# A one-core transformer layer: GpSimd's remainder splits set behind the first norm, three groups of weights at other addresses, and a drain in another order

## The chip, the cores and the metric

The kernel runs on one core of a Trainium2 chip. The metric is the device time of one execution in microseconds (us). Five instruction queues matter: TensorE (PE, with its weight loads shown apart as PEld), VectorE (DVE), ScalarE (ACT), GpSimd (POOL) and SyncE (SP, which issues most DMAs). They run side by side and wait for each other by semaphores.

## The reference, cut to what matters

```python
h = base_weight.T[x] + lora_A[x] @ lora_B                  # 16 x 128 tokens, 256 wide
n = layernorm(h)                                           # "first norm"
q, k, v, g = n @ Wq, n @ Wk, n @ Wv, n @ Wg                # 256, 256, 512, 512 wide
gk = log_sigmoid(n @ gk_w1 @ gk_w2 + gk_b2) / 16           # decays, cumulated in chunks of 64
o = gated_linear_attention(q, k, v, gk)                    # 4 heads
o = o / rms(o) * g_norm_w * silu(g)
h = h + o @ Wo
m = layernorm(h)                                           # "second norm"
# 8 experts; expert e takes 16 positions of every one of the 16 sequences, 256 tokens
h = h + (silu(m @ w1[e]) * (m @ w3[e])) @ w2[e]            # 704 wide inside
```

## The kernel before

**Numbers in two parts.** Each fp32 operand of a large product is held as a high part (rounded to `float32r` by a copy, on ACT) and a low part, which is the remainder (original minus high, a subtraction on DVE or POOL). A product is three matmuls: high by high, high by low, low by high (`split_mm`, L1159 to L1161; `down`, L1463, L1464, L1466). In a matmul one operand is the stationary one, which is loaded first (PEld), and the other streams through ("moving"). The names in a row of PE stand in no fixed order for the two.

**Attention: 8 steps.** The 16 sequences are taken in pairs, `NP` = 8. Step `i` works on four pairs at once: `en` = i+1 enters (LoRA, first norm), `fw` = i goes forward (q, k, v, gates, decays), `bk` = i-1 goes back (values, head norm, gate, transposes), `cc` = i-2 closes (output projection, second norm). After the last step comes the drain, written out by hand on each engine for L = pair 7 and M = pair 6. Each engine has its own list of instructions in program order, and only the code's order and the semaphores set what runs when.

**Inside a step, the names that matter here.** PE begins a step with four transposes of `xn` (L1312), for which it waits on `xn_done` and on `olo_done`; then output projection, scores, rank-16 products, `gates`, `values`, q and k (24 matmuls, 256 columns of tokens moving, weights stationary), v and gate (12 + 6 + 6 matmuls, tokens stationary, 512 columns of weights moving). DVE's list in a step ends with `first_aggr`, `gated`, `first_normed` (L845, two `TENSOR_SCALAR` 128x256 from SBUF to SBUF that write `xn`), `gated_qk` (`qg`, `kg`), and `o_low` for the two halves (`o_lo`). POOL does the small arithmetic of the norms (`veps`, `rstd`, `ms`, `rr`), issues the gathers of the embedding rows for pair i+2 (steps 0 to 5 only, L450), and in steps 3 to 7 one `split_first` each: the remainder of chunk i-3 of expert 0's weights, `e_lo<-raw,e_hi`, a 128x512 and a 128x256 subtraction that read and write SBUF (L462, L466). ACT makes the high part of the same chunk before, in `split_high`. Chunk 5 is done in the drain.

**Experts: 8 in a row.** For each expert PE runs, for six chunks of the 704 inner columns, `up` (twelve matmuls a chunk, six in the last: weights `e_hi`/`e_lo` stationary, `x2_hi`/`x2_lo` moving, 256 columns) and `down` of an earlier chunk (six matmuls, four in the last chunk: `h_hi`/`h_lo`, which lie in the buffers `o_hi`/`o_lo`, stationary, the columns of w2 in `e_hi`/`e_lo` moving, 256 columns). That is 66 and 34 matmuls an expert.

**Addresses.** SBUF tensors lie one behind the other in the order of their `sb(...)` lines. Counted from those lines, in bytes within a partition and taken modulo 256: `x_hi`, `x_lo`, `x2_hi`, `x2_lo`, `wo_hi` and `wo_lo` begin at 128 (their slices too); `wa_hi`, `wa_lo`, `o_hi`, `o_lo` and `e_hi` at 192; `e_lo` at 64; the w2 columns, `PAD` = 16 elements behind w13, at 0 in `e_hi` and at 128 in `e_lo`.

Of the kernel before, what the change touches and what calls it, by code (L numbers as in the profile page):

```python
# [17 lines left out]
B, S, D = 16, 128, 256  # L18
VOCAB, RANK = 8000, 16
H, DV, CHUNK = 4, 128, 64  # L20
DK = D // H
NV = H * DV
GATE_NORM, EPS = 16.0, 1e-5
E, F = 8, 704
P = 128
# [15 lines left out]
RAW = W13 + FC * D  # L41
PAD = 16
BLK = 32
# [24 lines left out]
def layer_kernel(nc, ids, table, w_attn, w_o, low_rank, g_norm, w13, w2,  # L68
# [5 lines left out]
    with ctx:  # L74
# [7 lines left out]


        ident = sb("ident", [P, P])
        mask = sb("mask", [P, P])
# [19 lines left out]
        half_line = sb("half_line", [P, 16])  # L105
        wa_hi = sb("wa_hi", [P, KT, WCOLS - RANK], f32r)
        wa_lo = sb("wa_lo", [P, KT, WCOLS - RANK], f32r)
        o_hi = sb("o_hi", [P, 2, H, P], f32r)
        o_lo = sb("o_lo", [P, 2, H, P], f32r)
        e_hi = sb("e_hi", [P, RAW + 2 * PAD], f32r)  # L110
        e_lo = sb("e_lo", [P, RAW + 2 * PAD], f32r)
        raw = [sb(f"raw{s}", [P, RAW]) for s in range(2)]
# [158 lines left out]


        def chunk13(c):
            return (c * C13, C13 if c < FC - 1 else T13)
# [4 lines left out]
        def split2(c):  # L279

            return slice(W13 + PAD + c * D, W13 + PAD + (c + 1) * D) if isinstance(c, int) else bass.ds(c * D + (W13 + PAD), D)

# [142 lines left out]
        def _(pool):  # L425
# [78 lines left out]
            def step(i):  # L504
                en, bk, cc = i + 1, i - 1, i - 2
                if i == 0:

                    pool.wait_ge(wa_v_in, 16)
                    pool.wait_ge(wa_g_in, 16)
                if i + 2 < NP:  # L510
                    gather(i + 2)

                if first_chunk(i - 1):
                    split_first(i - 3)
                if on(cc):
                    second_rstd(cc)
                if on(bk):
                    head_scales(bk, 0)
                    head_scales(bk, 1)
                if on(en):  # L520
                    first_rstd(en)
# [3 lines left out]

            split_first(FC - 1)
            for t in range(2):
                head_scales(NP - 1, t)
            wait_apart(pool, mv2_done, NP - 1, pool_passed)
            second_minus_mean(NP - 2)  # L530
# [17 lines left out]
        def _(act):  # L548
# [104 lines left out]
            def step(i):  # L653
# [18 lines left out]
                if opened(fw):  # L672
                    act.wait_ge(wa_v_in, 16)
                    copy(wa_hi[:, :, WQKG - RANK:], wa_raw[:, :, WQKG:]).then_inc(wa_hi_done, 1)
                    act.wait_ge(wa_g_in, 16)
                    copy(wa_hi[:, :, WQK - RANK:WQKG - RANK], wa_raw[:, :, WQK:WQKG]).then_inc(wa_hi_done, 1)
                log_sigmoid(fw)
# [10 lines left out]
                if late(fw):  # L688
                    decays(fw)
                    square(bk, 1)  # L690
                    v_copy(fw, 0)
                    second_normed(cc)
                    v_copy(fw, 1)
                    x2_high(cc)
                    table_set(TABLE_SILU)
                    split_high(i)
                    return
# [23 lines left out]
            o_high(M, 0)  # L721
            square(L, 0)
            square(L, 1)
            silu(L, 0)
# [67 lines left out]
        def _(dve):  # L792
# [22 lines left out]

            def wa_low(part, cols):
                dve.wait_ge(wa_hi_done, part)
                own = slice(cols.start - RANK, cols.stop - RANK)
                nc.vector.tensor_tensor(wa_lo[:, :, own], wa_raw[:, :, cols],  # L819
                                        wa_hi[:, :, own].bitcast(f32), ALU.subtract).then_inc(wa_lo_done, 1)  # L820
# [107 lines left out]

            def second_norm(j):
                need(dve, mv2_done, j)  # L930
                wait_apart(dve, h2_done, j + 1, dve_passed)
                norm_stats(h2, 0, stats2, bn2_done)
                need(dve, shift2_done, j)
                norm_aggr(j, stats2, mv2, bn2_done, mv2_done, rstd2_done, xn2_done)
# [41 lines left out]

            wa_low(1, slice(RANK, WQK))
            open_lr_low(0)
# [25 lines left out]
            def step(i):  # L1004
# [14 lines left out]
                if opened(fw):  # L1019
                    wa_low(2, slice(WQKG, WCOLS))  # L1020
                    wa_low(3, slice(WQK, WQKG))
                    first_residual(en)
# [7 lines left out]
                if on(cc):  # L1030
                    second_residual(cc)
                    second_norm(cc)
                if isinstance(i, int) and i == 1:
# [39 lines left out]
            gated(L, 1)  # L1073
            o_low(L, 0)
            o_low(L, 1)
            second_residual(M)
            second_norm(M)

            def close_h2(t):
                dve.wait_ge(closing["wo"], t + 1)  # L1080
                nc.vector.tensor_tensor(Hres[:, 2 * L + t, 0:D], Hres[:, 2 * L + t, 0:D], close_wo[t][:, t * D:(t + 1) * D],
                                        ALU.add).then_inc(of(t, closing["h2"], h2_done), 1)

            close_h2(0)
            one_bn(stats, 0, 2 * L, closing["h2"], 1, closing["bn"])
            close_h2(1)
# [65 lines left out]
        def _(pe):  # L1152
            mm = nc.tensor.matmul

            def split_mm(out, w_pairs, x_pairs):
# [6 lines left out]
                return last  # L1162

            COL_Q, COL_K, COL_G, COL_V = 0, D, 2 * D, 2 * D + NV

# [243 lines left out]
            L, M = NP - 1, NP - 2  # L1409
            scores(L)  # L1410
            xt2(M - 1)
            o_transpose(M, 0)
            values(L, 0)
# [130 lines left out]
```

## Time and profile before

| | |
|---|---|
| median of 3 runs | 263.26 us (263.23 to 263.36) |
| the profiled execution's own time | 263.36 us |
| its span, first to last instruction | 261.6 us (1.8 us lie around it) |
| granted TensorE clock over the span | 1.00 |
| PE, DVE, ACT, POOL busy | 93%, 74%, 71%, 47% |
| attention steps 0 to 7 | 0 to 145 us |
| drain | 145 to 165.8 us |
| experts | 165.8 us to the last result at 259.4 us |

A granted clock of 1.00 is the upper of the two levels, 2.4 GHz. Matmuls overlap, and the duration that a row gives for one is longer than the distance to the next; what a run of matmuls costs is read from the start of its first and the start of what follows. A number in square brackets in a row of the timeline is the idle time of the engine ahead of it, and who ended it.

### The profile page before, as it was taken

Reading aid. Unit: us, or ns where it says so; the run is one execution under the profiler, and the core shown is the slowest. Engines: PE = TensorE matmul, PEld = TensorE weight load, DVE = VectorE, ACT = ScalarE, POOL = GpSimd, SP = SyncE. Lnnn points to the kernel's source line nnn. Section 1 sums busy time; section 2 is a strip of 40 time slices with the busy share of each in tenths; the row PEclk is TensorE's granted clock in tenths of the full one; section 3 lists DMA queues with packets and bytes.
Section 4 is the critical chain, followed back from the end, with each engine's and each line's share of the span. In section 5 each row is a group of like instructions: output and inputs, shape, how many; then the busy total and the mean of one; then the engine's idle time right before and its main releaser. Section 6 shows DMA issues by size and latency. Waiting matters only on the chain. (4 is left out here: it accounts for less than half of the span.)

```text
span 261.6 us, 5914 instructions
## 1 busy us (share of the span) xinstructions
PE 244.4 (93%) x1912; PEld 227.0 (87%) x1912; DVE 193.0 (74%) x446; ACT 187.0 (71%) x388; POOL 123.5 (47%) x150
## 2 busy tenths in 40 slices
PE   5699997999999999989989988999999999999994
PEld 5586886988989989879879777899999999999994
DVE  5648898897887978978977786566676667677653
ACT  2466877697796885956956864888787788778741
POOL 3424335174480761803804340276666767676500
PEclk9999999999999999999999999999999999999999
DMA  4697265103120121001001001694849595650211
GB/s 124 96 330 284 45 244 142 41 4 43 43 36 8 43 43 40 2 0 43 0 0 43 0 1 44 213 353 120 295 141 335 178 322 183 239 203 0 84 40 40
DMA packets 11673, 29.06 MB, mean 111 GB/s; under 512 B 1408, under 2 KB 6272, under 8 KB 11648
## 3 DMA queue, kind: packets, MB, share of 16 engines
q1 hardware_dynamic: 10880, 26.51, 29.4%
q0 software_dynamic: 768, 2.23, 5.1%
q8 instruction: 15, 0.25, 0.4%
q14 instruction: 10, 0.08, 0.1%
HBM read 24.54 MB, written 4.19 MB: 110 GB/s over the span
## 5 line engine op out<-in xcount | busy, mean ns | idle before, releaser
L539 POOL TENSOR_TENSOR e_lo<-raw,e_hi 128x512 fp32r<-128x512 f32 (+1 forms) x42 | 54.8, 1312 | 29.8 <-ACT e_hi L550 29.6
L1159 PE MATMUL bank<-x_hi,e_hi 128*128 128x256 f32 x176 | 48.7, 277 | 0.1
L1161 PE MATMUL bank<-x_hi,e_lo 128*128 128x256 f32 x176 | 48.6, 276 | 0.0
L1160 PE MATMUL bank<-x_lo,e_hi 128*128 128x256 f32 x176 | 48.6, 276 | 0.0
L550 ACT ACTIVATE e_hi<-raw 128x512 fp32r<-128x512 f32 (+2 forms) x96 | 47.2, 498 | 0.0
L1123 DVE TENSOR_TENSOR bank<-am,bank 128x256 f32<-128x256 f32 (+1 forms) x48 | 20.6, 429 | 24.9 <-ACT am L772 23.1
L550 ACT ACTIVATE o_hi<-bank 128x256 fp32r<-128x256 f32 (+1 forms) x64 | 28.0, 437 | 7.7 <-DVE bank L1123 4.5
L1159 PEld LDWEIGHTS bank<-x_hi,e_hi 128*128 128x128 f32 x176 | 33.0, 188 | 0.3 <-DVE x_lo L1095 0.3
L1161 PEld LDWEIGHTS bank<-x_hi,e_lo 128*128 128x128 f32 x176 | 33.0, 188 | 0.0
L1160 PEld LDWEIGHTS bank<-x_lo,e_hi 128*128 128x128 f32 x176 | 33.0, 188 | 0.0
L772 ACT ACTIVATE am<-bank 128x256 f32<-128x256 f32 (+1 forms) x48 | 18.3, 382 | 17.2 <-PE bank L1161 16.7
L1463 PE MATMUL bank<-e_hi,o_hi 128*128 128x256 f32 x96 | 26.6, 281 | 0.7 <-DVE o_hi L1131 0.7
L1159 PE MATMUL bank<-wa_hi,x_hi 128*128 128x512 f32 x64 | 26.6, 416 | 0.6 <-DVE wa_lo L819 0.4
L1464 PE MATMUL bank<-e_lo,o_hi 128*128 128x256 f32 x96 | 26.5, 280 | 0.0
L1161 PE MATMUL bank<-wa_hi,x_lo 128*128 128x512 f32 x64 | 25.2, 394 | 0.0
L1160 PE MATMUL bank<-wa_lo,x_hi 128*128 128x512 f32 x64 | 25.1, 393 | 0.0
L553 ACT ACT_TABLE_LOAD x18 | 23.1, 1283 | 1.1 <-PEq L1534 0.8
L450 POOL DMA_INDIRECT Hres<-table,ids_ok x16 | 16.8, 1047 | 14.2 <-DMA raw<-w_attn 7.7
L1466 PE MATMUL bank<-e_hi,o_lo 128*128 128x256 f32 x80 | 22.4, 280 | 0.0
L481 POOL TENSOR_SCALAR veps<-mv 128x2 f32<-128x2 f32 x6 | 1.2, 193 | 44.8 <-DVE mv L840 44.8
L1131 DVE TENSOR_TENSOR o_lo<-bank,o_hi 128x256 fp32r<-128x256 f32 x40 | 17.0, 425 | 5.7 <-ACT o_hi L550 2.3
L872 DVE SCALAR_TENSOR_TENSOR og<-bank,rr,sg 128x128 f32<-128x128 f32 x64 | 18.0, 344 | 2.0 <-POOL rr L494 1.9
(131 smaller groups left out, 690.1 us busy)
## 6 DMA issues: line engine op xcount, KB each, us to landing
raw<-w SPq DMA_DIRECT2D x16, 768.0 KB, 5.6
raw<-w SPq DMA_DIRECT2D x8, 640.0 KB, 4.6
sg<-scratch SPq DMA_DIRECT2D x8, 256.0 KB, 4.6
scratch<-h SPq DMA_DIRECT2D x14, 128.0 KB
out<-v_sb SPq DMA_DIRECT2D x7, 256.0 KB, 4.1
raw<-w_attn SPq DMA_DIRECT2D x2, 512.0 KB, 6.2
raw<-w_attn SPq DMA_DIRECT2D x1, 528.0 KB, 4.8
raw<-w_o SPq DMA_DIRECT2D x1, 512.0 KB, 3.9
```

The costliest lines, as they stand in the source:

```text
L539: nc.gpsimd.tensor_tensor(e_lo[:, a:a + n], raw[1 - s][:, a:a + n], e_hi[:, a:a + n].bitcast(f32), ALU.subtract).then_inc(w13_lo_done, 1)
L550: return nc.scalar.activation(dst, src, ACT.Copy)
L553: act.add_instruction(mybir.InstLoadActFuncSet(name=nc.get_next_instruction_name(), engine=mybir.EngineType.Activation, act_func_set_id=n))
L772: nc.scalar.activation(s_act[0:r, w:w + ET], gu_ps[c % 3][0:r, 0:ET], ACT.Silu).then_inc(act_done, 1)
L872: last = nc.vector.scalar_tensor_tensor(og[:, t, cols], o_bank(j, t)[:, cols], rr[:, t, h:h + 1], sg[:, t, cols], ALU.mult, ALU.mult)
L1123: nc.vector.tensor_tensor(product(c), s_act[0:r, w:w + ET], up, ALU.mult).then_inc(mul_done, 1)
L1159: mm(out, wh, xh, start=k == 0, stop=False)
L1160: mm(out, wh, xl, start=False, stop=False)
L1161: last = mm(out, wl, xh, start=False, stop=k == n - 1)
L1463: mm(y, h_hi[:, h], e_hi[:, a:a + D], start=c == 0, stop=False)
L1464: last = mm(y, h_hi[:, h], e_lo[:, a:a + D], start=False, stop=c == FC - 1)
L1466: last = mm(y, h_lo[:, h], e_hi[:, a:a + D], start=False, stop=False)
```

## The change

It has four parts that can be told apart.

1. **POOL in the steps.** `split_first` in steps 3 to 7 waits for `xn_done` to reach i+1, that is until DVE's `first_normed` of step i-1 is done. In the drain, `split_first(5)` stands behind both `head_scales` of pair 7.
2. **Addresses.** `wa_hi` and `wa_lo` get 64 more columns, and the columns of gate and v begin 32 elements (128 bytes) later. The w2 columns lie 48 elements behind w13 instead of 16, in tensors that are 32 elements longer. Modulo 256, v's and gate's columns go from 192 to 64, `e_lo` from 64 to 192, the w2 columns from 0 (`e_hi`) and 128 (`e_lo`) to 128 and 128; the others keep their remainder. Taken as stationary minus moving, modulo 256: v and gate go from 192 to 64; down from 192 (with `e_hi`) and 64 (with `e_lo`) to 64 and 64; up from 64 and 192 to 64 and 64; q, k and the output projection stay at 64.
3. **ACT and PE around the drain's start.** The table load for Silu moves from behind `x2_high` to ahead of `second_normed` in the last step, and the copy of chunk 5's high part moves behind `square(L, 0)`. PE transposes pair M's first half ahead of `xt2(M - 1)`.
4. **DVE at the drain's end.** `second_residual(M)` moves ahead of `o_low(L, 1)`, and `second_norm` is cut in two (`second_stats`, `second_aggr`) with `close_h2(0)` between.

```diff
-PAD = 16
+PAD2, PADW = 48, 32
...
-        wa_hi = sb("wa_hi", [P, KT, WCOLS - RANK], f32r)
-        wa_lo = sb("wa_lo", [P, KT, WCOLS - RANK], f32r)
+        wa_hi = sb("wa_hi", [P, KT, WCOLS - RANK + 2 * PADW], f32r)
+        wa_lo = sb("wa_lo", [P, KT, WCOLS - RANK + 2 * PADW], f32r)
...
-        e_hi = sb("e_hi", [P, RAW + 2 * PAD], f32r)
-        e_lo = sb("e_lo", [P, RAW + 2 * PAD], f32r)
+        e_hi = sb("e_hi", [P, RAW + 64], f32r)
+        e_lo = sb("e_lo", [P, RAW + 64], f32r)
...
+        COL_Q, COL_K, COL_G, COL_V = 0, D, 2 * D + PADW, 2 * D + PADW + NV
...
-            return slice(W13 + PAD + c * D, W13 + PAD + (c + 1) * D) if isinstance(c, int) else bass.ds(c * D + (W13 + PAD), D)
+            return slice(W13 + PAD2 + c * D, W13 + PAD2 + (c + 1) * D) if isinstance(c, int) else bass.ds(c * D + (W13 + PAD2), D)
...
                 if first_chunk(i - 1):
+                    pool.wait_ge(xn_done, i + 1)
                     split_first(i - 3)
...
+            for t in range(2):
+                head_scales(NP - 1, t)
             split_first(FC - 1)
-            for t in range(2):
-                head_scales(NP - 1, t)
...
-                    copy(wa_hi[:, :, WQKG - RANK:], wa_raw[:, :, WQKG:]).then_inc(wa_hi_done, 1)
+                    copy(wa_hi[:, :, COL_V:COL_V + NV], wa_raw[:, :, WQKG:]).then_inc(wa_hi_done, 1)
...
                     v_copy(fw, 0)
+                    table_set(TABLE_SILU)
                     second_normed(cc)
                     v_copy(fw, 1)
                     x2_high(cc)
-                    table_set(TABLE_SILU)
-                    split_high(i)
                     return
...
             o_high(M, 0)
             square(L, 0)
+            split_high(L)
             square(L, 1)
...
-            def second_norm(j):
+            def second_stats(j):
                 need(dve, mv2_done, j)
                 wait_apart(dve, h2_done, j + 1, dve_passed)
                 norm_stats(h2, 0, stats2, bn2_done)
+
+            def second_aggr(j):
                 need(dve, shift2_done, j)
                 norm_aggr(j, stats2, mv2, bn2_done, mv2_done, rstd2_done, xn2_done)
...
             o_low(L, 0)
+            second_residual(M)
             o_low(L, 1)
-            second_residual(M)
-            second_norm(M)
...
+            second_stats(M)
             close_h2(0)
+            second_aggr(M)
...
             scores(L)
+            o_transpose(M, 0)
             xt2(M - 1)
-            o_transpose(M, 0)
```

Three places of the order. First, POOL in step 6, after the norm's small arithmetic of step 5 (`e_lo<-raw0,e_hi` is the remainder split). Before:

```order
L499 TENSOR_SCALAR veps<-mv 128x2 [waits rstd_done,mv_done]
L502 TENSOR_TENSOR rstd<-veps,minus_half 128x2 [waits xn_done,veps_done]
L462 TENSOR_TENSOR e_lo<-raw0,e_hi 128x512 [waits w13_hi_done]
L466 TENSOR_TENSOR e_lo<-raw0,e_hi 128x256 [waits w2_hi_done]
L481 TENSOR_SCALAR veps2<-mv2 128x2 [waits mv2_done,rstd2_done,shift2_done]
L475 TENSOR_SCALAR minus_mean2<-mv2 128x2
```

With the change:

```order
L503 TENSOR_SCALAR veps<-mv 128x2 [waits rstd_done,mv_done]
L506 TENSOR_TENSOR rstd<-veps,minus_half 128x2 [waits xn_done,veps_done]
L466 TENSOR_TENSOR e_lo<-raw0,e_hi 128x512 [waits w13_hi_done,xn_done]
L470 TENSOR_TENSOR e_lo<-raw0,e_hi 128x256 [waits w2_hi_done]
L485 TENSOR_SCALAR veps2<-mv2 128x2 [waits mv2_done,rstd2_done,shift2_done]
L479 TENSOR_SCALAR minus_mean2<-mv2 128x2
```

Nothing has moved in the list, but the first split now waits for `xn_done` as well.

Second, ACT from the last step into the drain (`x_hi<-bank 128x2x8x32` is `x2_high`, `o_hi<-bank` is `o_high(M, 0)`, `sq` are the squares of pair L, `e_hi<-raw` is the high part of chunk 5). Before:

```order
L550 ACTIVATE v_sb<-bank 128x512
L597 ACTIVATE xn<-h,shift,rstd 128x256 x2
L550 ACTIVATE v_sb<-bank 128x512
L550 ACTIVATE x_hi<-bank 128x2x8x32
L553 ACT_TABLE_LOAD
L550 ACTIVATE e_hi<-raw 128x256 x2
L550 ACTIVATE o_hi<-bank 128x512
L569 ACTIVATE sq<-bank 128x512 x2
L587 ACTIVATE sg<-bank 128x512
```

With the change:

```order
L555 ACTIVATE v_sb<-bank 128x512
L558 ACT_TABLE_LOAD
L602 ACTIVATE xn<-h,shift,rstd 128x256 x2
L555 ACTIVATE v_sb<-bank 128x512
L555 ACTIVATE x_hi<-bank 128x2x8x32
L555 ACTIVATE o_hi<-bank 128x512
L574 ACTIVATE sq<-bank 128x512
L555 ACTIVATE e_hi<-raw 128x256 x2
L574 ACTIVATE sq<-bank 128x512
```

The table load stands three places earlier, and `o_hi` and the first `sq` are no longer behind the table load and the two copies of weights.

Third, DVE in the drain, from `gated(L, 0)` on (`h<-Hres,bank` is `second_residual(M)`, `Hres<-Hres,bank` is `close_h2`, the first `BN_STATS` and `BN_AGGR` pair is pair M's second norm). Before:

```order
L872 SCALAR_TENSOR_TENSOR og<-bank,rr,sg 128x128 x4
L878 TENSOR_TENSOR o_lo<-bank,o_hi 128x512
L872 SCALAR_TENSOR_TENSOR og<-bank,rr,sg 128x128 x4
L878 TENSOR_TENSOR o_lo<-bank,o_hi 128x512 x2
L926 TENSOR_TENSOR h<-Hres,bank 128x512
L832 BN_STATS stats<-h 128x6 x2
L840 BN_AGGR mv<-stats 128x2 x2
L1081 TENSOR_TENSOR Hres<-Hres,bank 128x256
L965 BN_STATS stats<-Hres 128x6
L1081 TENSOR_TENSOR Hres<-Hres,bank 128x256
L969 BN_AGGR mv<-stats 128x2
```

With the change:

```order
L877 SCALAR_TENSOR_TENSOR og<-bank,rr,sg 128x128 x4
L883 TENSOR_TENSOR o_lo<-bank,o_hi 128x512
L877 SCALAR_TENSOR_TENSOR og<-bank,rr,sg 128x128 x4
L883 TENSOR_TENSOR o_lo<-bank,o_hi 128x512
L931 TENSOR_TENSOR h<-Hres,bank 128x512
L883 TENSOR_TENSOR o_lo<-bank,o_hi 128x512
L837 BN_STATS stats<-h 128x6 x2
L1088 TENSOR_TENSOR Hres<-Hres,bank 128x256
L845 BN_AGGR mv<-stats 128x2 x2
L972 BN_STATS stats<-Hres 128x6
L1088 TENSOR_TENSOR Hres<-Hres,bank 128x256
```

`h<-Hres,bank` stands ahead of the last `o_lo`, and one `Hres<-Hres,bank` between pair M's statistics and their aggregation.

## Rows read from the trace of the kernel before

**Rows 1.** Busy time by stretch: loop, then experts (busy us per engine, clock, DMA).

```profile
44.00:140.00 96.00, 93.00 (x712) 83.87 (x711) 80.34 (x176) 73.51 (x127) 42.86 (x67) 1.00 0.12 26
...
166.00:262.00 96.00, 92.24 (x800) 91.83 (x799) 60.85 (x154) 69.06 (x181) 54.83 (x42) 1.00 0.53 184
```

**Rows 2.** Timeline of PE, first transposes of two steps (start, duration, idle before).

```profile
94.81 0.60 PE L1312 MATMUL bank<-ident,xn 128*128 128x128 f32 x4
...
113.53 0.63 PE L1312 MATMUL bank<-ident,xn 128*128 128x128 f32 x4 [1.25 <-DVE o_lo L878]
```

**Rows 3.** Timeline of DVE, same two steps.

```profile
92.02 0.79 DVE L845 TENSOR_SCALAR xn<-Hres,mv,rstd 128x256 f32 x2
...
109.46 2.12 DVE L845 TENSOR_SCALAR xn<-Hres,mv,rstd 128x256 f32 x2
...
112.71 1.27 DVE L878 TENSOR_TENSOR o_lo<-bank,o_hi 128x512 fp32r<-128x512 f32 x2
```

**Rows 4.** Timeline of POOL, same two steps.

```profile
94.52 1.30 POOL L462 TENSOR_TENSOR e_lo<-raw,e_hi 128x512 fp32r<-128x512 f32 x1
...
109.40 1.29 POOL L462 TENSOR_TENSOR e_lo<-raw,e_hi 128x512 fp32r<-128x512 f32 x1
```

**Rows 5.** Groups by line and shape: up, down (busy us, mean ns).

```profile
L1159 PE MATMUL bank<-x_hi,e_hi 128*128 128x256 f32 x176 | 48.7, 277 | 0.1
...
L1463 PE MATMUL bank<-e_hi,o_hi 128*128 128x256 f32 x96 | 26.6, 281 | 0.7 <-DVE o_hi L1131 0.7
```

**Rows 6.** Timeline of PE: first matmuls of successive runs.

```profile
63.70 0.28 PE L1159 MATMUL bank<-wo_hi,o_hi 128*128 128x256 f32 x1
...
64.95 0.28 PE L1161 MATMUL bank<-wo_hi,o_lo 128*128 128x256 f32 x1
...
70.42 0.39 PE L1159 MATMUL bank<-wa_hi,x_hi 128*128 128x512 f32 x1
...
73.17 0.60 PE L1202 MATMUL bank<-ident,xn 128*128 128x128 f32 x4
...
85.07 0.29 PE L1159 MATMUL bank<-x_hi,wa_hi 128*128 128x256 f32 x1
...
87.91 0.40 PE L1159 MATMUL bank<-wa_hi,x_hi 128*128 128x512 f32 x1
...
182.24 0.28 PE L1159 MATMUL bank<-x_hi,e_hi 128*128 128x256 f32 x1
...
183.60 0.28 PE L1463 MATMUL bank<-e_hi,o_hi 128*128 128x256 f32 x1
...
184.31 0.28 PE L1159 MATMUL bank<-x_hi,e_hi 128*128 128x256 f32 x1
```

**Rows 7.** Timeline of ACT in the drain.

```profile
146.85 0.60 ACT L550 ACTIVATE x_hi<-bank 128x512 fp32r<-128x512 f32 x1 [0.99 <-PE bank L1202]
147.47 1.28 ACT L553 ACT_TABLE_LOAD   x1
...
149.87 0.59 ACT L569 ACTIVATE sq<-bank 128x512 f32<-128x512 f32 x1
```

**Rows 8.** Timeline of DVE in the drain.

```profile
150.49 0.69 DVE L863 TENSOR_REDUCE ss<-sq 128x4 f32<-128x512 f32 x1 [1.28 <-ACT sq L569]
...
154.32 1.12 DVE L872 SCALAR_TENSOR_TENSOR og<-bank,rr,sg 128x128 f32<-128x128 f32 x4
...
158.26 0.69 DVE L878 TENSOR_TENSOR o_lo<-bank,o_hi 128x512 fp32r<-128x512 f32 x1 [2.09 <-ACT o_hi L550]
158.87 0.68 DVE L926 TENSOR_TENSOR h<-Hres,bank 128x512 f32<-128x512 f32 x1
...
160.73 0.25 DVE L840 BATCH_NORM_AGGREGATE mv<-stats 128x2 f32<-128x6 f32 x2 [0.28 <-DVE stats L832]
```

**Rows 9.** Timeline of PE in the drain.

```profile
155.50 0.66 PE L1253 MATMUL bank<-ident,og 128*128 128x128 f32 x4 [0.78 <-DVE og L872]
...
165.82 0.39 PE L1159 MATMUL bank<-x_hi,e_hi 128*128 128x256 f32 x1
```

More of the change, by code:

```diff
@@ L524, in _ @@
                 step(i)
-            split_first(FC - 1)
             for t in range(2):
                 head_scales(NP - 1, t)
+            split_first(FC - 1)
             wait_apart(pool, mv2_done, NP - 1, pool_passed)
@@ L673, in step @@
                     act.wait_ge(wa_v_in, 16)
-                    copy(wa_hi[:, :, WQKG - RANK:], wa_raw[:, :, WQKG:]).then_inc(wa_hi_done, 1)
+                    copy(wa_hi[:, :, COL_V:COL_V + NV], wa_raw[:, :, WQKG:]).then_inc(wa_hi_done, 1)
                     act.wait_ge(wa_g_in, 16)
-                    copy(wa_hi[:, :, WQK - RANK:WQKG - RANK], wa_raw[:, :, WQK:WQKG]).then_inc(wa_hi_done, 1)
+                    copy(wa_hi[:, :, COL_G:COL_G + NV], wa_raw[:, :, WQK:WQKG]).then_inc(wa_hi_done, 1)
                 log_sigmoid(fw)
@@ L814, in _, with wa_low @@
             wo_scaled, wo_hi_done = sem("wo_scaled"), sem("wo_hi_done")
-            def wa_low(part, cols):
+            def wa_low(part, cols, at):
                 dve.wait_ge(wa_hi_done, part)
-                own = slice(cols.start - RANK, cols.stop - RANK)
+                own = slice(at, at + cols.stop - cols.start)
                 nc.vector.tensor_tensor(wa_lo[:, :, own], wa_raw[:, :, cols],
@@ L974, in one_normed @@
                                         ALU.subtract, ALU.mult).then_inc(done, 1)
-            wa_low(1, slice(RANK, WQK))
+            wa_low(1, slice(RANK, WQK), COL_Q)
             open_lr_low(0)
@@ L1019, in step @@
                 if opened(fw):
-                    wa_low(2, slice(WQKG, WCOLS))
-                    wa_low(3, slice(WQK, WQKG))
+                    wa_low(2, slice(WQKG, WCOLS), COL_V)
+                    wa_low(3, slice(WQK, WQKG), COL_G)
                     first_residual(en)
@@ L1031, in step @@
                     second_residual(cc)
-                    second_norm(cc)
+                    second_stats(cc)
+                    second_aggr(cc)
                 if isinstance(i, int) and i == 1:
@@ L1162, in split_mm @@
                 return last
-            COL_Q, COL_K, COL_G, COL_V = 0, D, 2 * D, 2 * D + NV
             def weights(c0, n):
```

## The prediction

> **What bounds the kernel now.** I read the busy times by stretch first: TensorE is busy 93.0 of 96 us in the loop and 92.2 of 96 us with the experts, the next engine 80.3 and 69.1 us [rows 1]. So time can come from three places only: gaps of PE, the pace of its matmuls, and the drain between the two stretches, where a chain over all engines sets the end. For the gaps I read PE's timeline at the first transposes of each step. A step normally begins with no gap to speak of, as at 94.81; at 113.53 PE has been idle for 1.25 us, and DVE's `o_lo` is what ended it [rows 2]. The same gap stands at the next step (132.30). DVE's timeline says why `o_lo` is late: the two instructions of `first_normed` take 0.79 us in one step and 2.12 us in the other [rows 3]. POOL's timeline says what differs: where POOL still has gathers to issue, its remainder split starts at 94.52, after the norm; where it has none, the split starts at 109.40, 0.06 us ahead of the norm at 109.46, and lasts 1.29 us [rows 4]. The norm loses 1.33 us, about the length of that split.
>
> **Part 1, POOL's split behind the norm.** The new wait is already met in steps 3 to 5 (the norm ends at 92.81, the split starts at 94.52) and holds the split back in steps 6 and 7, by about 0.8 us. What lies beside the split then is `gated_qk` and `o_low`, which read PSUM and one SBUF operand; in the other steps the same kind lies beside it at its usual length, so I cost that at nothing (the bound: if each split took its 1.29 us from them, the gain would be zero). Behind the waiting split in POOL's list stands the second norm's arithmetic of the next step, which waits some 10 us for DVE anyway (POOL is busy 43 of 96 us in the loop [rows 1]). So `o_lo` comes 1.33 us earlier in two steps. PE was idle for 1.25 us by modelled ends, which lie a little late, so it can take nearly all: 1.3 us a step, **2.6 us**.
>
> **Part 2, the addresses.** An `up` run of twelve matmuls goes from 182.24 to 183.60, 113.3 ns each; the `down` run of six behind it takes until 184.31, 118.3 ns each [rows 6]. The groups show the same 4 ns over all executions, 281 against 277 [rows 5]. Both move 256 columns at a granted clock of 1.00. What differs is which operand lies where: by the remainders in the section on the change, `down` with `e_hi` is the pair at 192, and so are v and gate; the output projection, all at 64, takes 1.25 us for eleven distances from 63.70 to 64.95, 113.6 ns each [rows 6]. The change puts every large product at 64. That the remainder is the cause is my reading, not shown: `up` with `e_lo` also stands at 192 and is not slow, and q and k, at 64, took from 85.07 to 87.91 for 24, which is 118.3 ns each [rows 6]. I take it that `down` goes to the pace of `up`: six chunks, of which the last has four matmuls, with (118.3 - 113.3) x 34 = 0.17 us an expert by these rounded starts, and 4 ns x 34 = 0.14 us by the groups' means; 0.15 us x 8 experts = **1.2 us**. The bounds are 0 and 1.4 us. Nothing takes this back: in this stretch DVE is busy 63% and ACT 72% of the time [rows 1].
>
> For v and gate, twelve matmuls of 512 columns go from 70.42 to 73.17, 229 ns each [rows 6]. Two of 256 at the fast pace are 226.7 ns; the least I can work out is 512 columns at 2.4 GHz, 213.3 ns, plus the 6.6 ns by which a fast matmul of 256 exceeds its own 106.7 ns, 220 ns. So 192 of them hold 0.5 to 1.7 us of PE's time. But in the steps from 1 on, PE waits at the next step's transposes for DVE's chain, which does not depend on v and gate, so most of it turns into waiting. Left are 24 in step 0, 12 in step 7 and 12 in the drain: at 2.5 to 9 ns each 0.1 to 0.4 us. I take **0.2 us**.
>
> The Trainium skill ("SBUF — State Buffer", section "Who interferes with whom") says that PE has two independent read ports, for the moving operand and for the weight load, and never waits for anyone. By that rule an address changes nothing, and the sum would be without the two terms of this part. It is the first rival below.
>
> **Part 3, the start of the drain.** Before, the first square of pair L on ACT starts at 149.87, behind `x2_high` (146.85), the table load (147.47, 1.28 us) and two copies of weights [rows 7]; DVE has waited 1.28 us for it at 150.49 [rows 8]. Now the table load falls ahead of pair 5's norm on ACT, partly into the idle time of 0.99 us; the norm comes 1.3 us later, PE's `xt2` and with it `x2_high` some 0.6 us later (I follow the list by these durations), and the square starts as soon as PE has pair L's values, about 148.8. On DVE `x2_low` and `gated(M, 1)` move back by those 0.6 us, so of the 1.28 us wait 0.7 us goes. POOL, where `split_first(5)` no longer stands ahead of `head_scales(L)`, follows at once, and `gated(L, 1)` (154.32, then the transposes at 155.50 after an idle 0.78 us [rows 8, 9]) comes 0.7 us earlier. PE had nothing else to do in these 0.78 us, so it can take 0.7 us whole: **0.7 us**. The postponed split is not wanted before expert 0's last chunk, some 9 us later, which hides it. The bounds are 0 (the pushed `x2_high` costs as much as is won) and 0.9 us.
>
> **Part 4, the end of the drain.** The chain of waits runs from the last `o_lo` (158.26) over `h` (158.87), the statistics and `mv` (160.73) to ACT, POOL, ACT, DVE and PE's first expert matmul at 165.82 [rows 8, 9]. Now `h` runs while DVE waits for ACT's last `o_hi`, ahead of `o_lo`. From `o_lo` to `mv` before: 2.47 us. With the change: `o_lo` 0.61, two statistics 0.65, `close_h2(0)` 0.35 (its matmuls end about when `o_lo` starts), no empty time ahead of the aggregation: 1.61 to 1.65 us. That is **0.8 us**, and all behind it is a chain. `close_h2(1)` now has to wait for PE's last projection, but pair L's norm on ACT stands behind pair M's and has 0.5 us of room. The bounds are 0.4 and 0.9 us.
>
> **The sum.** 2.6 + 1.2 + 0.2 + 0.7 + 0.8 = 5.5 us. The profiled execution took 263.36 us itself (span 261.6), 0.10 us over the median of 263.26; 263.36 - 5.5 = 257.9 us, and I leave the 0.1 us.
>
> **The rivals.**
> - *Addresses don't matter* (the page's rule, as a mechanism: 118 ns belongs to `down` itself, through its PSUM bank or its position behind `up`). For it: q and k at 64 with 118 ns in one step [rows 6]. Against: the steady 113 ns of all other products at 64. Time 257.9 + 1.4 = 259.3. Chance 0.15.
> - *The experts' stream falls into the slow pace.* q and k at unchanged addresses run at 113 ns in one step and 118 in another, so the pace seems to hold once entered. If 528 `up` matmuls take 5 ns more, 2.6 us, and `down` gains nothing: 257.9 + 1.4 + 2.6 = 261.9. Chance 0.07.
> - *The drain gives half or nothing*, because another wait (ACT's `x2_high`, PE's last projection) ends next: 258.6 to 259.4. Chance 0.14.
> - *POOL's split hurts what it now lies beside*, and the step gains half: 259.2. Chance 0.05.
> - *More than I count*: v and gate at 220 ns also shorten steps: 256.8. Chance 0.08.
> - *Slower than before.* With all pairs at 64, every weight load might meet the moving reads, and the 800 expert matmuls run at a pace no row shows. The average is now 115 ns; the other parts give 4.1 us, so it decides from 4100 / 800 = 5.1 ns more, 120 ns on average. At twice the excess seen (122.7 ns) it costs 6.2 us: 263.36 - 4.1 + 6.2 = 265.5. Against it: nothing at 64 ran over 118.3 ns for long. Chance 0.02.
>
> **How the numbers follow.** My forecast of 257.9 (257.3 to 258.5) has 0.49. The range goes up over the drain's rival and the first one to 259.8, and down to 256.8 for the case of more. What is outside is the slow pace, the slower case and scraps, under 0.2. Less than 0.2% (0.5 us) can't be told from no change here; only the slower case and some mishaps together end there: faster 0.96, same 0.01, slower 0.03.
>
> **What would show it.** Step by step: `first_normed` at 0.8 us in all steps and no 1.25 us idle ahead of the transposes in steps 6 and 7; 113.53 - 94.81 = 18.7 us of that step down to 17.4 us, and the next one alike; a `down` run of six in 0.68 us and an expert (100 matmuls) in 11.33 us instead of 11.5; v and gate between 220 and 227 ns; the first square of pair L near 148.8 on the old clock and the transposes of pair L's second half without idle time; the first expert matmul 4.1 to 4.3 us earlier than 165.82. The forecast is wrong if `down` keeps 118 ns, if `up` leaves 113 ns, or if the drain's two steps overlap, so that only one of them counts.

## The result, and the profile after

The change takes 258.38 us (median of 20 runs) against 263.38 us before (20 runs): ratio 0.9823, 95% interval 0.9801 to 0.9844. (The ratio leaves out the two longest executions, which count as slow, and is not that of the medians, 0.981.) The forecast was 257.9 us, the range 256.8 to 259.8.

The median hides something that the kernel before does not have: the 20 executions of the change are of two kinds. Sixteen took 258.09 to 258.96 us, four 261.70 to 262.26 us, and nothing lies between; those of before took 263.10 to 264.21 us. The profiled execution of the change is of the upper kind: 261.70 us, span 259.9. So its trace shows parts 1, 3 and 4 much as the other trace of this kernel does, but the experts as in one execution out of five. The lower kind is shown from a second run of the same kernel (258.49 us, span 256.8), "the repeat" below.

**The steps.** PE's first transposes of steps 5, 6 and 7, in the trace after (start, duration, engine, line, ...):

```profile
94.90 0.63 PE L1319 MATMUL bank<-ident,xn 128*128 128x128 f32 x4
...
112.24 0.61 PE L1319 MATMUL bank<-ident,xn 128*128 128x128 f32 x4
...
129.59 0.61 PE L1319 MATMUL bank<-ident,xn 128*128 128x128 f32 x4
```

The distances are 17.34 and 17.35 us, where step 5 to 6 took 18.72 us before [rows 2], and no row has idle time ahead of it. DVE and POOL say why, answering [rows 3, 4]:

```profile
109.55 0.73 DVE L850 TENSOR_SCALAR xn<-Hres,mv,rstd 128x256 f32 x2
...
111.39 0.68 DVE L883 TENSOR_TENSOR o_lo<-bank,o_hi 128x512 fp32r<-128x512 f32 x1
```

```profile
110.36 1.30 POOL L466 TENSOR_TENSOR e_lo<-raw,e_hi 128x512 fp32r<-128x512 f32 x1 [0.85 <-DVE xn L850]
```

The norm takes 0.73 us instead of 2.12 us, POOL's split starts behind it after waiting 0.85 us, and takes its old 1.30 us; `o_lo` beside the second half keeps its 0.68 us. The Trainium skill ("SBUF — State Buffer", section "Who interferes with whom") says that DVE and GpSimd share one pair of ports as a lock, and that whoever comes first keeps it for a whole instruction. The trace agrees: the norm lost 1.39 us when a 1.29 us split began 0.06 us ahead of it.

**The drain.** ACT in the trace after, answering [rows 7]:

```profile
144.75 0.60 ACT L555 ACTIVATE x_hi<-bank 128x512 fp32r<-128x512 f32 x1 [0.27 <-PE bank L1209]
145.25 0.59 ACT L555 ACTIVATE o_hi<-bank 128x512 fp32r<-128x512 f32 x1
146.04 0.60 ACT L574 ACTIVATE sq<-bank 128x512 f32<-128x512 f32 x1 [0.20 <-PE bank L1226]
146.53 0.72 ACT L555 ACTIVATE e_hi<-raw 128x256 fp32r<-128x256 f32 x2
```

The steps have put everything 2.71 us earlier (132.30 to 129.59), so the square at 146.04 is 148.75 on the old clock, 1.12 us earlier than 149.87. DVE at the end of the drain, answering [rows 8]:

```profile
150.86 1.12 DVE L877 SCALAR_TENSOR_TENSOR og<-bank,rr,sg 128x128 f32<-128x128 f32 x4
...
154.11 0.69 DVE L931 TENSOR_TENSOR h<-Hres,bank 128x512 f32<-128x512 f32 x1 [0.70 <-PE bank L1170]
154.80 0.69 DVE L883 TENSOR_TENSOR o_lo<-bank,o_hi 128x512 fp32r<-128x512 f32 x1
...
156.06 0.40 DVE L1088 TENSOR_TENSOR Hres<-Hres,bank 128x256 f32<-128x256 f32 x1
156.43 0.25 DVE L845 BATCH_NORM_AGGREGATE mv<-stats 128x2 f32<-128x6 f32 x2
...
157.32 0.42 DVE L1088 TENSOR_TENSOR Hres<-Hres,bank 128x256 f32<-128x256 f32 x1 [0.28 <-PE bank L1170]
```

`gated(L, 1)` starts 3.46 us earlier, of which 2.71 us are the steps'. `h` runs ahead of the last `o_lo`, and the aggregation has no empty time ahead of it. `mv` comes 160.73 - 156.43 = 4.30 us earlier, so part 4 gave 0.84 us there. But the first expert matmul comes only 3.98 us earlier (165.82 before [rows 9]):

```profile
161.84 0.38 PE L1168 MATMUL bank<-x_hi,e_hi 128*128 128x256 f32 x1
```

Between them stands the chain from `mv` over ACT to POOL's `shift`. The chain of waits of the trace after, start and duration of each piece:

```profile
157.28 0.04 POOLq L475
157.32 0.38 issue
157.70 0.03 POOLq L547
...
157.74 0.20 POOL shift L476
```

POOL has what it waits for (ACT's `rstd`) and still spends 0.38 us between two of its queue's own pieces, which the chain calls issue. The next section shows the same piece at 0.07 us. So 0.3 us of what the drain has gained by `mv` are lost again on POOL.

**The experts.** In the profiled execution, `up` and `down` by groups (busy us, mean ns of one):

```profile
L1168 PE MATMUL bank<-x_hi,e_hi 128*128 128x256 f32 x176 | 49.6, 282 | 0.1
...
L1470 PE MATMUL bank<-e_hi,o_hi 128*128 128x256 f32 x96 | 26.7, 282 | 0.7 <-DVE o_hi L1140 0.7
```

and in the repeat:

```profile
L1168 PE MATMUL bank<-x_hi,e_hi 128*128 128x256 f32 x176 | 48.7, 277 | 0.1
...
L1470 PE MATMUL bank<-e_hi,o_hi 128*128 128x256 f32 x96 | 26.3, 278 | 0.7 <-DVE o_hi L1140 0.7
```

Before, `up` had 277 and `down` 281 ns [rows 5]. After, either both have the longer time or both the shorter. The starts show it, answering [rows 6]: a run of v and gate to the transposes behind it, and a run of twelve `up`, of six `down` and the next `up`, in the trace after,

```profile
70.58 0.39 PE L1168 MATMUL bank<-wa_hi,x_hi 128*128 128x512 f32 x1
...
73.37 0.60 PE L1209 MATMUL bank<-ident,xn 128*128 128x128 f32 x4
...
178.67 0.28 PE L1168 MATMUL bank<-x_hi,e_hi 128*128 128x256 f32 x1
...
180.08 0.28 PE L1470 MATMUL bank<-e_hi,o_hi 128*128 128x256 f32 x1
...
180.79 0.28 PE L1168 MATMUL bank<-x_hi,e_hi 128*128 128x256 f32 x1
```

and in the repeat:

```profile
178.27 0.28 PE L1168 MATMUL bank<-x_hi,e_hi 128*128 128x256 f32 x1
...
179.63 0.28 PE L1470 MATMUL bank<-e_hi,o_hi 128*128 128x256 f32 x1
...
180.31 0.28 PE L1168 MATMUL bank<-x_hi,e_hi 128*128 128x256 f32 x1
```

After: 1.41 / 12 = 117.5 ns for `up`, 0.71 / 6 = 118 ns for `down`. The repeat: 1.36 / 12 and 0.68 / 6, 113.3 ns for both. Both traces hold their pace from the first expert to the last. 800 matmuls at some 4.4 ns more are 3.5 us, the distance of the two kinds.

v and gate take 2.79 / 12 = 232.5 ns, where they took 229 ns in the step of [rows 6]. But before the change they did not take that in every step. The run from 87.91, behind q and k at 118.3 ns [rows 6], ends where this row begins:

```profile
90.71 0.60 PE L1202 MATMUL bank<-ident,xn 128*128 128x128 f32 x4
```

That is 2.80 / 12 = 233.3 ns. Eight traces have v and gate at the old addresses (before, and experiments 1, 3, 5, 6, 10, 11, 12 below). In steps 2 to 6 their twelve take 229 to 230 ns in 32 of 40 steps, and 233 to 234 ns in the 8 steps in which q and k just ahead took 117.5 ns or more. So there the pace of one run goes over into the next. At the new addresses (six traces) they take 232.5 ns or more in all 30 steps, in 29 of them behind q and k at 114 ns.

The granted clock is not the reason for the two kinds. The same 30 us of the experts' stretch, in the trace after and in the repeat (window, its length, then busy us and count of PE, of PEld, DVE, ACT, POOL, the clock, DMA share, GB/s):

```profile
200.00:230.00 30.00, 30.00 (x257) 30.00 (x256) 19.96 (x52) 23.44 (x62) 20.31 (x16) 1.00 0.66 219
```

```profile
200.00:230.00 30.00, 30.00 (x267) 30.00 (x266) 21.13 (x55) 24.44 (x66) 21.58 (x17) 1.00 0.67 229
```

PE has no gap in either, the clock is 1.00 in both, the upper level of 2.4 GHz, and one has 257 matmuls where the other has 267.

### The profile page after: what moved, and what is told of

Read it like the earlier page. It is cut to its first block, busy times and chain, and to the rows that moved or that the text cites. A ratio compares the mean times of both kernels' runs of the same rounds, so it can differ in the third digit from the quotient of the medians.

```text
span 259.9 us, 5919 instructions
## 1 busy us (share of the span) xinstructions
PE 246.0 (95%) x1912; PEld 228.4 (88%) x1912; DVE 190.2 (73%) x446; ACT 186.6 (72%) x388; POOL 123.4 (47%) x150
## 4 chain that ended last, share of the span: by engine, by line
PE 79%; DVE 7%; issue 3%; ACT 2%; POOL 1%; DVEq 0%; POOLq 0%
PE bank L1168 17%; PE bank L1169 17%; PE bank L1170 17%; PE bank L1226 5%; PE bank L1470 4%; PE bank L1471 4%; PE bank L1285 3%; PE bank L1473 3%; PE bank L1260 2%; PE bank L1268 1%; PE bank L1319 1%; DVE og L877 1%; PE bank L1209 1%; PE bank L1345 1%; PE bank L1361 1%
## 5 line engine op out<-in xcount | busy, mean ns | idle before, releaser
L1168 PE MATMUL bank<-x_hi,e_hi 128*128 128x256 f32 x176 | 49.6, 282 | 0.1
L1169 PE MATMUL bank<-x_lo,e_hi 128*128 128x256 f32 x176 | 49.5, 281 | 0.0
L1170 PE MATMUL bank<-x_hi,e_lo 128*128 128x256 f32 x176 | 49.5, 281 | 0.0
```

The lines of the kernel that those rows point to most:

```text
L1168: mm(out, wh, xh, start=k == 0, stop=False)
L1169: mm(out, wh, xl, start=False, stop=False)
L1170: last = mm(out, wl, xh, start=False, stop=k == n - 1)
```

## The experiments

All were timed in five rounds beside the kernel before. "Lower" and "upper" are the kinds of execution above.

**1. The wait alone.** Before, plus:

```diff
                 if first_chunk(i - 1):
+                    pool.wait_ge(xn_done, i + 1)
                     split_first(i - 3)
```

> The kernel before, with only the new wait of POOL's split in steps 3 to 7. If the split, starting just ahead of the norm, is what lengthens the norm: first_normed 0.8 us in all steps, PE's gap of 1.25 us gone in steps 6 and 7, 260.7 us (2.7 us less). If the norm's length has another cause, or if the split then lengthens what lies beside it: 262 to 263.4 us.

261.19 us (261.08 to 261.54) against 263.61; ratio 0.9910 [0.9897, 0.9923]. The first transposes of steps 5 and 7, and the end of the chain, in its trace:

```profile
95.28 0.63 PE L1313 MATMUL bank<-ident,xn 128*128 128x128 f32 x4
...
130.08 0.63 PE L1313 MATMUL bank<-ident,xn 128*128 128x128 f32 x4
```

```profile
159.80 0.19 POOL L472 TENSOR_TENSOR shift<-minus_mean,rstd 128x2 f32<-128x2 f32 x1 [0.67 <-ACT rstd L736]
```

The two steps between them take 34.80 us instead of 132.30 - 94.81 = 37.49 us, a gain of 2.69 us. Then 0.3 us are lost ahead of `shift`: POOL is idle for 0.67 us there. Since nothing else was changed, that loss belongs to part 1. Together 2.4 us, as measured.

**2. The addresses alone.** The change with parts 1, 3 and 4 undone:

```diff
-PAD = 16
+PAD2, PADW = 48, 32
...
-        e_hi = sb("e_hi", [P, RAW + 2 * PAD], f32r)
+        e_hi = sb("e_hi", [P, RAW + 64], f32r)
```

> The kernel before, with only the new addresses. Theory: with every product at remainder 64 the experts' matmuls have two paces that hold themselves, 113.3 and about 117.8 ns. Then the runs fall in two clusters, near 262.1 us (all 800 at 113.3 ns: 1.2 us less than 263.4) and near 265.6 us (up at 117.8 ns too), and the profile shows one pace in all of up and down. Rival, that down's pace has nothing to do with its address: 263.2 to 263.4 us in all runs and down at 118 beside up at 113. v and gate, at 232 ns in the one profile with the change, should be no faster than 229 ns.

262.57 us over 12 runs; ratio 0.9978 [0.9955, 1.0]. Ten lie between 262.35 and 262.70, one took 264.43 and one 265.71, the latter 3.2 us above them as an upper one would be, and 2.1 us slower than before. The one at 264.43 had a granted clock of 0.985 over its span, the others 0.997 or more. The ten are 1.1 us under before; with the other two in, the interval reaches 1.0. In its trace (262.36 us) `down` is at the pace of `up`:

```profile
180.79 0.28 PE L1167 MATMUL bank<-x_hi,e_hi 128*128 128x256 f32 x1
...
181.47 0.28 PE L1469 MATMUL bank<-e_hi,o_hi 128*128 128x256 f32 x1
...
182.16 0.28 PE L1167 MATMUL bank<-x_hi,e_hi 128*128 128x256 f32 x1
```

Here the rows are six `up` and six `down`, 0.68 and 0.69 us.

**3. The drain alone.** Before with parts 3 and 4 and POOL's order in the drain:

```diff
+            for t in range(2):
+                head_scales(NP - 1, t)
             split_first(FC - 1)
...
             o_low(L, 0)
+            second_residual(M)
             o_low(L, 1)
```

> The kernel before, with only the drain's new order (parts 3 and 4, POOL's order in the drain included). From the profile with the change, 0.68 us come at the first of the drain's steps and 0.54 us at its end: 262.1 us. If the two overlap when the steps before them are not changed: 262.5 to 262.8 us.

261.92 us (261.74 to 262.00); ratio 0.9934 [0.9921, 0.9947]. PE at the start of step 7, DVE and POOL in its trace:

```profile
132.42 0.63 PE L1318 MATMUL bank<-ident,xn 128*128 128x128 f32 x4 [1.29 <-DVE o_lo L882]
```

```profile
153.80 1.12 DVE L876 SCALAR_TENSOR_TENSOR og<-bank,rr,sg 128x128 f32<-128x128 f32 x4
...
159.37 0.25 DVE L844 BATCH_NORM_AGGREGATE mv<-stats 128x2 f32<-128x6 f32 x2
```

```profile
160.35 0.20 POOL L476 TENSOR_TENSOR shift<-minus_mean,rstd 128x2 f32<-128x2 f32 x1 [0.35 <-ACT rstd L739]
```

`gated(L, 1)` comes 0.52 us earlier although step 7 began 0.12 us later in this trace (132.42 against 132.30): 0.64 us for part 3. `mv` comes 1.36 us earlier, 0.84 us more, for part 4. And POOL is idle for only 0.35 us ahead of `shift`, as it was before. The medians give 1.7 us for both, this trace 1.5 us. The sum 2.4 + 1.1 + 1.7 = 5.2 us is, within 0.1 us, what the change gives in its lower kind (median 258.30, 5.1 us): the parts add up.

**4. The change again**, unchanged, for the two kinds.

> The whole change once more. Twenty runs lay at 258.1 to 259.0 us (sixteen) and 261.7 to 262.3 us (four). If the two clusters are the two paces of the experts' matmuls, a profile of a run near 258.3 us shows up and down at 113.3 ns and an expert in 11.33 us, one near 261.9 us shows 117.8 ns and 11.8 us, and the attention steps alike in both. If the clusters have another cause, the difference of 3.5 us lies elsewhere.

258.49, 258.70, 259.72, 261.94, 262.00 and 262.01 us; ratio 0.9896 [0.9856, 0.9935]. Both kinds again, three executions of the upper. The one at 259.72 had a granted clock of 0.993, the others 0.997 or more. With this many upper ones the median is 260.83 us.

**5. All but the addresses.** The change with:

```diff
-PAD2, PADW = 48, 32
+PAD2, PADW = 16, 0
...
-        e_hi = sb("e_hi", [P, RAW + 64], f32r)
-        e_lo = sb("e_lo", [P, RAW + 64], f32r)
+        e_hi = sb("e_hi", [P, RAW + 32], f32r)
+        e_lo = sb("e_lo", [P, RAW + 32], f32r)
```

> The whole change, but with every weight at its address of before. Theory (two paces of the experts' stream, which only the new addresses leave open; the other parts add up): 3.7 to 4.0 us under before, about 259.6 to 259.9 us, and all executions within 0.5 us of each other; down at 118 ns a matmul, up at 113.3, v and gate at 229 ns. Rival A (the drain's new order or the new wait is what makes executions of the change differ by 3.5 us): some executions stand 3 us or more above the others. Rival B (the parts overlap): under 3.3 us of gain.

259.48 us (259.36 to 259.58); ratio 0.9848 [0.9834, 0.9862]. One kind only. Nor did any execution with the experts' weights at their old addresses stand 3 us above the others: none of 66 of the kernel before (in the result and beside the experiments) and none of 21 in experiments 1, 3, 5 and 7. So the two kinds come with the addresses. In the lower kind the addresses are worth 259.48 - 258.3 = 1.1 to 1.2 us, in the upper they cost 2.4 us.

**6. v and gate back**: the change with `PAD2, PADW = 48, 0`.

> The whole change, but v's and gate's columns at their addresses of before; the experts' weights stay at the new ones. Theory (the experts' pairs alone make the two paces; v's and gate's 4 ns more are hidden behind the wait at a step's transposes): 258.1 to 258.5 us with some executions 3.5 us higher, near 261.9; v and gate at 229 ns again; 0.1 to 0.3 us under the change in the same kind of execution, from step 0, step 7 and the drain. Rival (v's and gate's stream leaves the engine in the state in which the slow executions begin): no execution near 261.9.

258.22, 258.30, 258.31, 258.39, 261.73 and 261.86 us; ratio 0.9856 [0.9806, 0.9906]. Both kinds: the experts' addresses alone open them. The gain over the change in the same kind is nothing that can be measured (lower medians 258.30 and 258.31).

**7. The experts back**: the change with `PAD2, PADW = 16, 32` and both expert tensors `RAW + 32` long.

> The whole change, but the experts' weights at their addresses of before; v and gate stay at the new ones. Theory: one kind of execution, 259.7 to 260.1 us, down at 118 ns and up at 113.3 ns, v and gate at 233 ns, at most 0.3 us over the kernel with all addresses of before. Rival (v's and gate's addresses make the slow kind): executions 2 us or more apart.

Five at 259.50 to 259.71 us and one at 261.19; ratio 0.9863 [0.9841, 0.9885]. The median, 259.56, is 0.08 us over experiment 5, and the two ranges overlap: v's and gate's new addresses cost 0 to 0.1 us rather than give 0.2. The one at 261.19 is 1.5 us above the others, less than half of the distance between the kinds. It had a granted clock of 0.991, the others 0.998 or more.

**8. Only the pair of `up` with `e_lo` back.** The change with:

```diff
-        e_hi = sb("e_hi", [P, RAW + 64], f32r)
-        e_lo = sb("e_lo", [P, RAW + 64], f32r)
+        e_hi = sb("e_hi", [P, RAW + 96], f32r)
+        e_lo = sb("e_lo", [P, RAW + 32], f32r)
...
-                    last = mm(y, h_hi[:, h], e_lo[:, a:a + D], start=False, stop=c == FC - 1)
+                    last = mm(y, h_hi[:, h], e_lo[:, b:b + D], start=False, stop=c == FC - 1)
```

where `b` is chunk c's place 16 elements behind w13. `up` with `e_lo` is at 192 as before, all else at 64.

> The whole change, but e_lo begins at remainder 64 again, and the low part of w2 has its own offset in it. So up with e_lo is the pair at 192 as before the change, up with e_hi and all of down are at 64. Theory (a run of matmuls in which the e_lo pair of up stands at 192 always falls back to 113.3 ns, and down at 64 keeps the pace it finds): one kind of execution only, 258.1 to 258.6 us, all of up and down at 113.3 ns in each. Rival A (the two paces are open whatever the addresses, and down at 64 is enough for them): some executions near 261.9. Rival B (down takes 118 ns behind a pair at 192): 259.6 us.

258.35 us (258.23 to 258.48); ratio 0.9805 [0.9792, 0.9819]. Its trace:

```profile
178.16 0.28 PE L1172 MATMUL bank<-x_hi,e_hi 128*128 128x256 f32 x1
...
179.52 0.28 PE L1474 MATMUL bank<-e_hi,o_hi 128*128 128x256 f32 x1
...
180.20 0.28 PE L1172 MATMUL bank<-x_hi,e_hi 128*128 128x256 f32 x1
```

All at 113.3 ns.

**9. `down` at 192, `up` at 64.** The change with `PAD2, PADW = 16, 32`, the tensors still `RAW + 64` long.

> The whole change, but the columns of w2 lie 16 elements behind w13 again, in tensors as long as the change's: both high and low part then begin at 0, so all of down is the pair at 192, and all of up stays at 64. Theory (up at 64 keeps whatever pace it finds, and only up's low pair at 192 brought it back to 113.3 ns; down at 192 enters the slow pace): every execution has up and down at 117.8 ns, 261.7 to 262.1 us, so slower than with all addresses of before (259.5) though fewer pairs than there are at 192. Rival A (each run of matmuls has the pace of its own addresses, and two kinds of execution come from elsewhere): up at 113.3 ns, down at 118, 259.5 us. Rival B (down at 192 in both parts is fast, the mixture was slow): 258.4 us.

261.47 us (261.22 to 261.72); ratio 0.9921 [0.9907, 0.9934]. No `up` address differs from the change, only `down`'s do, and yet `up` is slow in its trace from 176.6 us on, early in the second expert:

```profile
184.38 0.28 PE L1168 MATMUL bank<-x_hi,e_hi 128*128 128x256 f32 x1
...
185.79 0.28 PE L1470 MATMUL bank<-e_hi,o_hi 128*128 128x256 f32 x1
...
186.50 0.28 PE L1168 MATMUL bank<-x_hi,e_hi 128*128 128x256 f32 x1
```

1.41 / 12 = 117.5 ns. Ahead of that, in the first expert, `up` runs at 113.9 ns between runs of `down` at 118 ns, which the theory did not expect. Against experiment 7, where only `up` with `e_lo` differs (and `e_lo`'s half of `down`), this costs 1.9 us. So the pace of a run is not that of its own addresses alone. That it simply takes over the pace of the run before it is not shown: the first expert of this trace speaks against it, the 8 steps of v and gate above speak for it.

**10. Two waits instead of five.** Experiment 8 with v and gate back, and:

```diff
-                    pool.wait_ge(xn_done, i + 1)
+                    if i >= 6:
+                        pool.wait_ge(xn_done, i + 1)
```

> The kernel in which e_lo begins at 64, with v's and gate's columns at their addresses of before, and POOL waits for xn_done in steps 6 and 7 alone, where the wait is not met anyway (two added instructions instead of five). Theory for the experts: one kind of execution, up and down at 113.3 ns. Theory for the 0.33 us that POOL loses ahead of shift at the drain's end in every kernel with the wait: it hangs on where the instruction stands in POOL's stream, so with three instructions fewer ahead of it it may go or stay; if it goes, 0.35 us idle ahead of shift and 257.9 to 258.1 us. Rival (it comes with the split's later end in step 7, whatever the number of instructions): 0.67 us idle again and 258.2 to 258.4 us.

257.97 us (257.92 to 258.78); ratio 0.9798 [0.9784, 0.9812], the fastest version. The same stretch of the chain as above:

```profile
157.37 0.04 POOLq L479
157.41 0.07 issue
157.47 0.03 POOLq L552
...
157.51 0.21 POOL shift L480
```

0.07 us of issue instead of 0.38. The loss does not come from holding the split back in steps 6 and 7, which this kernel does too. Nor does it come from the addresses, which differ here as well: experiment 6 has v and gate at the same place, experiment 8 the experts' weights, and both have POOL idle for 0.67 us ahead of `shift`, as all eight traces with a wait in each of the steps 3 to 7 have. Here it is 0.35 us, as in the three traces without a wait.

**11. Those two waits repeated**, three times over in step 6 and twice in step 7.

> The kernel with two waits of POOL (257.97 us), but the wait in step 6 written three times over and that in step 7 twice: five instructions again, and nothing waits for anything new. Theory (the 0.33 us ahead of POOL's shift hang on the number of instructions ahead of it in POOL's stream): 0.67 us idle ahead of shift again and 258.2 to 258.4 us. Rival (they come from a wait in steps 3 to 5, which is met when it is reached): 0.35 us idle and 257.9 to 258.0 us. The experts' addresses are those of the kernel with two waits; the theory of the paces expects no execution near 261.9.

258.04 us (257.94 to 258.24); ratio 0.9787 [0.9761, 0.9814]. 0.35 us idle ahead of `shift`, so no loss. But its profile counts 5,917 instructions, one more than experiment 10's 5,916 and not three more (before: 5,914, the change: 5,919). So it did not restore the number of instructions, and it does not tell the two theories apart.

**12. Without part 4.** Experiment 10 with DVE's order at the drain's end as before.

> The kernel with two waits of POOL (257.97 us), but DVE's order at the drain's end as before the change (part 4 undone). Theory (part 4 is worth what it gave by itself, 0.87 us, when POOL loses nothing ahead of shift): 258.8 to 258.9 us, mv of pair M's second norm 0.8 to 0.9 us later, first expert matmul as much. Rival (the parts share a wait at the drain's end, so that it is worth only 0.54 us as the change's own trace has it): 258.5 us. No execution 3 us above the others.

258.93 us (258.78 to 258.94); ratio 0.9818 [0.9792, 0.9844]. `mv` in experiment 10, then in this one:

```profile
156.52 0.25 DVE L850 BATCH_NORM_AGGREGATE mv<-stats 128x2 f32<-128x6 f32 x2
```

```profile
157.31 0.25 DVE L850 BATCH_NORM_AGGREGATE mv<-stats 128x2 f32<-128x6 f32 x2 [0.28 <-DVE stats L842]
```

0.79 us in the trace, 0.96 us by the medians: the part is worth about what it gave alone (0.84 us in the trace).

## Why the prediction was right, and where it was not

The time of 257.9 us was 0.5 us low, inside the forecast's own range of 257.3 to 258.5. That it was inside is in part luck. The sum describes the lower kind of execution only, and 16 of the 20 happened to be of that kind. In experiment 4, the same kernel, three of six were upper, and the median of 260.83 us lies outside even the wide range, which ended at 259.8. By its terms, in the lower kind:

- **Part 1, 2.6 us.** The mechanism and the size in the steps are right: 2.7 us by experiment 1, 2.6 to 2.7 us in the two traces of the change. The step that failed is that nothing behind the split would notice the wait. POOL's `shift` in the drain comes 0.3 us late with five waits and not with two. Net 2.4 us.
- **Part 2, `down`, 1.2 us.** 1.1 us in most executions, by 118 to 113.3 ns. The step that failed is that `up` at 64 would hold 113 ns. At 64 it held whichever pace the execution had fallen into. The prediction had this as a rival at 261.9 us with 0.07; it was 4 of 20 executions of the change, and 10 of 44 with those of experiments 2, 4 and 6, which have the same expert addresses (the ones at 259.72 and 264.43 counted as lower). It had even noted the sign, q and k at 64 with 118 ns in one step, and the trace before had a second such step (from 121.29, 117.9 ns).
- **Part 2, v and gate, 0.2 us.** The sign of the pace was wrong. The pair at 192 had 229 ns in most steps, at 64 it has 232.5 ns, and the kernel loses 0 to 0.1 us. That is little, as most of them lie beside the wait at the next transposes, as the prediction said. "All at 64 is fast" fell here too.
- **Part 3, 0.7 us**: 0.64 us alone, 3.46 - 2.71 = 0.75 us in the trace of the change, the square at 148.75 of a foretold 148.8.
- **Part 4, 0.8 us**: 0.84 us alone, 0.79 us in experiment 12. From the last `o_lo` to `mv` it is 156.43 - 154.80 = 1.63 us, where 1.61 to 1.65 us were foretold. That the first expert matmul came 3.98 us earlier, and not 4.1 to 4.3 us, is POOL's 0.3 us again.

2.4 + 1.1 + 0.7 + 0.8 = 5.0 us, or 4.9 us with v and gate at their worst, where 5.1 us was measured in the lower kind and 5.0 us by the medians of all.

The rival that an address changes nothing fell: experiments 5 and 8 differ in addresses alone and by 1.1 us, experiments 8 and 9 by 3.1 us, the latter with `up` at 117.5 against 113.3 ns. The Trainium skill ("SBUF — State Buffer", section "Who interferes with whom") says that PE never waits for anyone and that its two read ports are independent. In these runs the placement of the two operands changes the pace, and here the runs decide; whether the operands meet at a port or elsewhere is not shown. The rivals in the drain and at POOL's split fell by experiments 3, 12 and 1, and the rival of "more than I count" by 6 and 7. The slower case came in one form that the prediction did not price: the addresses alone in the upper kind, 265.71 us in experiment 2.

What is shown of the two paces: they come with the experts' addresses (5, 6, 7), `down` at 192 leads `up` at 64 into the slow one (9), and with `up` and `e_lo` at 192 no execution was slow in 20 (experiments 8, 10, 11, 12; at 10 of 44, none in 20 would have a chance of (34/44)^20 = 0.6%, if each execution fell by itself; but the upper ones come in groups, four of the first six of the change and the last three of experiment 4, so the chance is larger). That the `e_lo` pair at 192 resets the pace is the reading that foretold the times of 8 and 9; it is not shown in itself. What stays open: what is behind the distance of 64 or 192, why the same distance slows `down` and not `up`, and what makes an execution fall into one kind or the other. It is not even shown that the remainder modulo 256 is the right measure. Counted modulo 512 from the same `sb(...)` lines, the pair of `up` at 192 is at 192, and the pair of `down` at 192 is at 448; no experiment here was made to tell the two ways of counting apart.

The few executions in between are no third pace, as far as these runs show. Those at 259.72, 261.19 and 264.43 are the ones with the lowest granted clock of their experiments (0.993, 0.991, 0.985), and so are the highest of the kernel before beside experiments 5 to 8 and beside 11 and 12 (264.37 at 0.992, 265.18 at 0.991). The upper kind has 0.998 to 1.00. No trace of such an execution was kept, so where the clock fell is open.

Of POOL's 0.3 us it is open whether the number of instructions in its list decides or the waits in steps 3 to 5, which are met when POOL comes to them.

## What to carry to other kernels

A split or copy of GpSimd that starts a moment ahead of an SBUF-to-SBUF operation of VectorE can cost that operation the whole split; one wait for VectorE's result moves it behind, but put the wait only where the two meet. Time a change of addresses over enough executions to see two kinds, and if one profile shows every matmul 4 ns longer at a full clock, ask for the runs before it as well as for its own operands. Keeping one product of the stream at its old distance was worth more than the tidy rule "all alike": with 10 of 44 executions in the upper kind, the new expert addresses as the change has them gain (34 x 1.2 - 10 x 2.4) / 44 = 0.4 us on the mean (an estimate), experiment 8's 1.1 us in every execution seen.

## What was not expected of the hardware

- One program at fixed addresses has two paces for 800 back-to-back matmuls of 256 columns, 113.3 and 117.5 ns at a granted clock near 1.00, and holds one for a whole execution: 258.3 or 262 us.
- A distance between the two operands of 192 bytes modulo 256 went with 118 ns for `down`, with 113.3 ns for `up`, and, in 32 of 40 steps, with the shorter of 229 and 232.5 ns for v and gate. There is no good remainder as such.
- Three more waits of POOL in steps 3 to 5, which are met on arrival, went with 0.3 us more issue time at one of its instructions over 60 us later (94.52 in [rows 4] to 157.74).
